# One ring of seven PSUM banks in place of three separate rings in a decoder layer

**Profiler page.** How to read it: one execution, slowest core, us unless ns; L and a number is a source line. 1 busy time by engine, 2 the same in 40 slices (tenths; PEclk the granted TensorE clock), 3 DMA queues, 4 the chain that set the end, 5 groups by cost and what they waited for, 6 DMA issues and landing times.

```text
span 164.0 us, 3418 instructions; the slowest of 8 cores (158.4 to 164.0 us)
## 1 busy us (share of the span) xinstructions
PE 141.2 (86%) x1203; PEld 88.6 (54%) x1217; DVE 113.2 (69%) x316; ACT 99.9 (61%) x207; POOL 44.2 (27%) x89
## 2 busy tenths in 40 slices
PE   6599939089997899899799996999989999887993
PEld 6488827065554565354346443444434554286992
DVE  1529569048997759959698787698997634177682
ACT  3114204324669869994877796698887678733440
POOL 1335800602500054254320703001021032225150
PEclk9959999957999999999999999999999999999999
DMA  4798999990017640535000016000000000000102
GB/s 137 184 207 187 239 257 254 192 205 0 8 39 205 174 168 1 133 89 167 1 4 1 1 35 161 3 2 5 3 0 5 0 0 1 4 0 0 64 4 72
DMA packets 17027, 13.17 MB, mean 80 GB/s; under 512 B 1104, under 2 KB 16336, under 8 KB 16976
## 3 DMA queue, kind: packets, MB, share of 16 engines
q1 hardware_dynamic: 16816, 12.39, 31.6%
q0 software_dynamic: 192, 0.52, 1.3%
HBM read 6.03 MB, written 0.52 MB: 40 GB/s over the span
## 4 chain that ended last, share of the span: by engine, by line
PE 55%; DVE 11%; DMA 10%; ACT 9%; SPq 7%; issue 5%; POOL 1%; ACTq 0%; POOLq 0%
PE pv_ps L722 12%; PE score_ps L706 10%; PE max_ps L697 10%; SPq L310 5%; ACT probs L898 5%; PE side L547 4%; DVE mx L951 4%; DMA w_stage<-w_down_dram 4%; DMA lq<-mT 3%; PE side L602 3%; PE max_ps L602 2%; PE side L568 2%; PE side L525 2%; DMA rows<-x_dram 2%; PE score_ps L710 2%
## 5 line engine op out<-in xcount | busy, mean ns | idle before, releaser
L898 ACT ACTIVATE probs<-score_ps 128x512 f32<-128x512 f32 x104 | 57.0, 597 | 19.2 <-PE score_ps L710 10.6
L951 DVE TENSOR_REDUCE mx<-max_ps 128x1 f32<-128x512 f32 x64 | 40.8, 684 | 6.4 <-PE max_ps L697 6.1
L959 DVE CUSTOM_DVE_ANT_0 max_scratch<-max_ps,max_mask 128x128 bf16<-128x128 f32 (+3 forms) x64 | 27.8, 487 | 11.4 <-PE max_ps L697 10.7
L706 PE MATMUL score_ps<-lq,lk_self 128*128 128x256 bf16 (+1 forms) x96 | 17.0, 265 | 6.3 <-DMA lq<-mT 3.6
L706 PE MATMUL score_ps<-lq,lk_cross 128*128 128x256 bf16 x128 | 20.3, 274 | 0.9 <-ACT probs L898 0.4
L722 PE MATMUL pv_ps<-probs,v_cross 128*32 128x256 f32 x256 | 20.4, 391 | 0.5 <-ACT probs L898 0.3
L697 PE MATMUL max_ps<-lk_cross,lq 128*128 128x512 bf16 x55 | 19.3, 383 | 1.4 <-DMA lq<-parts_q 0.8
L421 POOL CAST mxp<-mx 128x8 bf16<-128x8 f32 x16 | 3.0, 190 | 56.0 <-DVE mx L959 34.7
L697 PE MATMUL max_ps<-lk_self,lq 128*128 128x128 bf16 (+3 forms) x59 | 14.0, 324 | 3.0 <-DMA lk_self<-parts_k 1.6
L706 PEld LDWEIGHTS score_ps<-lq,lk_cross 128*128 128x128 bf16 x128 | 11.1, 98 | 6.7 <-ACT probs L898 3.1
L706 PEld LDWEIGHTS score_ps<-lq,lk_self 128*128 128x128 bf16 x96 | 9.3, 102 | 9.4 <-ACT probs L898 4.3
(11 more groups left out here) (138 smaller groups left out, 250.3 us busy)
## 6 DMA issues: line engine op xcount, KB each, us to landing
lq<-parts_q SPq DMA_DIRECT2D x21, 128.0 KB, 2.9
lk_cross<-w_stage SPq DMA_DIRECT2D x12, 128.0 KB, 2.4
lk_self<-parts_k SPq DMA_DIRECT2D x11, 128.0 KB, 4.6
w_stage<-w_gate_dram SPq DMA_DIRECT2D x1, 768.0 KB, 8.2
w_stage<-w_up_dram SPq DMA_DIRECT2D x1, 768.0 KB, 5.8
w_stage<-w_down_dram SPq DMA_DIRECT2D x1, 768.0 KB, 5.9
rows<-x_dram SPq DMA_DIRECT2D x2, 256.0 KB, 3.2
lq<-lq_rows_dram SPq DMA_DIRECT2D x2, 256.0 KB, 8.5
```

What stands on the lines that cost most here:

```text
L706: last = nc.tensor.matmul(score_ps[n % RING][:, wd * c:wd * c + wd], LK[u][:, GH * g + h, 128 * kt:128 * kt + 128], LQ[:, GH * g + h, q0:q ...
L898: nc.scalar.activation(P[n % P_RING][:, heads[0]:heads[-1] + 1, 0:wd], score_ps[e % RING][:, 0:len(heads) * wd].rearrange("p (h c) -> p h ...
L951: nc.vector.tensor_reduce(mx[j % MAX_AHEAD][:, r - HT * b, heads[0]:heads[0] + 1], ps[:, 0:keys], AX.X, ALU.max).then_inc(s_max, 1)
L959: last = nc.vector.tensor_tensor_reduce(max_scratch[n % 2][:, of], ps[:, of], max_mask[:, T - keys:T], 1.0, -3e38, ALU.add, ALU.max, mx[j ...
```

**Old kernel.**

- times of three executions: 165.3, 178.92, 178.69 us
- span of the profiled execution, slowest core: 164.0 us
- spans of the eight cores: 158.4 to 164.0 us
- TensorE busy: 141.2 us (86%)
- VectorE busy: 113.2 us (69%)
- ScalarE busy: 99.9 us (61%)
- GpSimd busy: 44.2 us (27%)
- 104 exponentials, 128x512: 57.0 us, 597 ns each
- 64 reductions of cross maxima, 128x512: 40.8 us, 684 ns each

**Task.**

```python
def attn(x, Wq, Wk, Wv, Wo):      # self-attention, causal, ALiBi
    q, k, v = (heads(x @ W.T) for W in (Wq, Wk, Wv))
    s = q @ k.T * 16 ** -0.5 - slope[h] * (qpos - kpos)
    return merge(softmax(where(kpos <= qpos, s, -inf)) @ v) @ Wo.T

def xattn(q, ctx):                 # 16 heads, keys and values are ctx
    return merge(softmax(heads(q) @ heads(ctx).T / 4) @ heads(ctx))

def ffn(x, wg, wu, wd):            # integer weights / 127, 768 hidden
    return (silu(x @ wg.T) * (x @ wu.T)) @ wd.T

x = x + attn(layernorm(x), Wq, Wk, Wv, Wo)
x = x + xattn(layernorm(x), ctx)
x = x + ffn(layernorm(x), wg, wu, wd)
```

**Modification.** All banks but `pv_ps` become one ring of seven. A generator lists every fill of a bank in TensorE's order (scores, maxima, side items), and the n-th fill takes bank n mod 7. TensorE's order within a step is now written out as a string (S a score fill, M a maxima fill, W the weighted sum of the step before, B the side items); it spells the order that the loop had, and the tables of side items name the same steps by number. The order of instructions on all engines thus stays as it was.

```diff
-    RING, MAX_RING, P_RING = 2, 3, 3
+    BANKS, P_RING = 7, 3
...
+    ORDER = [
+        "SSMMWMMB", "SMWMB",
+        "SSMMWMMB", "SMMWMMB",
+        "SSMWMMB", "SMWMMB",
...
+        "SSMWMMB", "SSMWMB", "SSMWMMB", "SSWMB",
+        "SSMWMB", "SSWB", "SSMWMMB", "SSWMB",
...
+    ]
...
-    def side_bank(item):
-        if item in BEFORE + AFTER:
-            return BANKED.index(item) % (2 + MAX_RING)
-        return BANKED.index(item) % 2
+    def filled():
+        yield from (item for item in PROLOGUE if item[0] != "warm")
+        for n, step in enumerate(STEPS):
+            fill, ahead, side = iter(range(len(score_fills(*step)))), iter(HOSTED[step]), iter(BESIDE[step])
+            for what in ORDER[n]:
+                if what == "S":
+                    yield ("score", *step, next(fill))
+                elif what == "M":
+                    yield ("max", *next(ahead))
+                elif what == "b":
+                    yield next(side)
+                elif what == "B":
+                    yield from side
+        for item in AFTER:
+            if item[0] != "dn":
+                yield item
+            elif item[1] % HT == 0:
+                yield from (item, ("dn", item[1] + 1))
+
+    FILLED = [what for what in filled() if what[0] not in NO_BANK]
+
+    def bank_of(*what):
+        return FILLED.index(what) % BANKS
...
-        score_ps = [bank(f"score_ps{i}") for i in range(RING)]
-        max_ps = [bank(f"max_ps{i}") for i in range(MAX_RING)]
+        ring = [bank(f"bank{i}") for i in range(BANKS)]
         pv_ps = bank("pv_ps")
-        side_ps = [bank(f"side{i}") for i in range(2)] + max_ps
...
-                at = n % MAX_RING
-                max_banks[at].take((s_max, n + 1))
+                at = bank_of("max", j, i)
+                banks[at].take((s_max, n + 1))
...
-                score_banks[n % RING].take((s_exp, n + 1))
+                at = bank_of("score", j, kt, i)
+                banks[at].take((s_exp, n + 1))
...
-                    ahead = hosted(j, kt)
-                    fills = len(score_fills(j, kt))
-                    for c in range(fills):
-                        scores(j, kt, c)
-                    for k, i in ahead[:len(ahead) // 2]:
-                        max_product(k, i)
-                    if trailing:
-                        weigh(*trailing)
-                    for k, i in ahead[len(ahead) // 2:]:
-                        max_product(k, i)
+                    fill, ahead, side = iter(range(len(score_fills(j, kt)))), iter(hosted(j, kt)), iter(BESIDE[j, kt])
+                    for what in ORDER[STEP_NO[j, kt]]:
+                        if what == "S":
+                            scores(j, kt, next(fill))
+                        elif what == "M":
+                            max_product(*next(ahead))
...
+                        elif trailing:
+                            weigh(*trailing)
```

More of the change, by code:

```diff
@@ L151, in decoder_kernel @@
     for kind, at in SIDE_AT.items():
-        for n, step in enumerate(at):
-            BESIDE[step].append((kind, n))
+        for i, n in enumerate(at):
+            BESIDE[STEPS[n]].append((kind, i))
     AFTER = [("ot", NJ - 1), ("x2", 1), ("gu", 3), ("gu", 4), ("ln3", 1), ("gu", 5), ("dn", 0), ("yt", 1), ("dn", 1)]
@@ L158, in decoder_kernel @@
     NO_BANK = ("wc", "wf", "wz", "any", "vx", "ln2", "x2", "ln3")
-    ITEMS = BEFORE + FIRST + [item for step in STEPS for item in BESIDE.get(step, [])] + AFTER
-    BANKED = [item for item in ITEMS if item[0] not in NO_BANK]
-    def side_bank(item):
-        if item in BEFORE + AFTER:
-            return BANKED.index(item) % (2 + MAX_RING)
-        return BANKED.index(item) % 2
+    ITEMS = [item for item in PROLOGUE if item[0] not in ("max", "warm")] + [item for step in STEPS for item in BESIDE[step]] + AFTER
+    def filled():
[19 more added lines that the diff above has]
+        return FILLED.index(what) % BANKS
     es = ExitStack()
@@ L399, in _ @@
                         send_parts(sp, ("kx", m))
-                if step in LOAD_STEP:
-                    load_ffn(LOAD_STEP[step])
+                if n in LOAD_STEP:
+                    load_ffn(LOAD_STEP[n])
             for r in range(NT):
@@ L519, in _ @@
             pv_bank = Bank()
-            score_banks, max_banks, side_banks = ([Bank() for _ in range(n)] for n in (RING, MAX_RING, 2))
-            side_banks += max_banks
+            banks = [Bank() for _ in range(BANKS)]
             def transposes(to, src, tiles, m):
@@ L528, in half_transposes @@
             def half_transposes(item, src, signal, free):
-                at = side_bank(item)
-                side_banks[at].take(free)
+                at = bank_of(*item)
+                banks[at].take(free)
                 for m in range(KC):
-                    last = transposes(side_ps[at][:, HALF * m:HALF * m + HALF], src, half_tiles(item[1]), m)
+                    last = transposes(ring[at][:, HALF * m:HALF * m + HALF], src, half_tiles(item[1]), m)
                 last.then_inc(signal, 1)
@@ L541, in project @@
             def project(item, w_sb):
-                at, b = side_bank(item), item[1]
-                side_banks[at].take((s_rest, split_no(item) + 1))
+                at, b = bank_of(*item), item[1]
+                banks[at].take((s_rest, split_no(item) + 1))
                 pe.wait_ge(s_xt, b + 1)
@@ L551, in values @@
             def values(item):
-                at, b = side_bank(item), item[1]
-                side_banks[at].take((s_v, b + 1))
+                at, b = bank_of(*item), item[1]
+                banks[at].take((s_v, b + 1))
                 for c, r in enumerate(half_tiles(b)):
                     for k in range(KC):
-                        last = nc.tensor.matmul(side_ps[at][:, D * c:D * c + D], xT[:, k, 128 * r:128 * r + 128], Wv[:, k, :],
+                        last = nc.tensor.matmul(ring[at][:, D * c:D * c + D], xT[:, k, 128 * r:128 * r + 128], Wv[:, k, :],
                                                 start=k == 0, stop=k == KC - 1)
@@ L560, in out_projection @@
             def out_projection(item):
-                at, b = side_bank(item), item[1]
-                side_banks[at].take((s_x1, b + 1))
+                at, b = bank_of(*item), item[1]
+                banks[at].take((s_x1, b + 1))
                 pe.wait_ge(s_at, b + 1)
@@ L572, in max_transposes @@
             def max_transposes(item):
-                at, j = side_bank(item), item[1]
-                side_banks[at].take((s_mt, j + 1))
+                at, j = bank_of(*item), item[1]
+                banks[at].take((s_mt, j + 1))
                 pe.wait_ge(s_mpart, 2 * j + 2)
                 for c in range(HT):
-                    last = nc.tensor.transpose(side_ps[at][:, :].bitcast(bf16)[:, 128 * c:128 * c + 128],
+                    last = nc.tensor.transpose(ring[at][:, :].bitcast(bf16)[:, 128 * c:128 * c + 128],
                                                mxp[:, j % MAX_AHEAD, c, :], ident_b[:, :])
@@ L581, in out_transposes @@
             def out_transposes(item):
-                at, j = side_bank(item), item[1]
-                side_banks[at].take((s_att, j + 1))
+                at, j = bank_of(*item), item[1]
+                banks[at].take((s_att, j + 1))
                 pe.wait_ge(s_pvout, j + 1)
                 for c in range(HT):
-                    last = nc.tensor.transpose(side_ps[at][:, 128 * c:128 * c + 128], pv_sb[:, 128 * c:128 * c + 128], ident[:, :])
+                    last = nc.tensor.transpose(ring[at][:, 128 * c:128 * c + 128], pv_sb[:, 128 * c:128 * c + 128], ident[:, :])
                 last.then_inc(s_ot_ps, 1)
@@ L593, in gate_up @@
             def gate_up(item, low_parts):
-                at, b, i = side_bank(item), item[1] // NHID, item[1] % NHID
-                side_banks[at].take((s_hid, item[1] + 1))
+                at, b, i = bank_of(*item), item[1] // NHID, item[1] % NHID
+                banks[at].take((s_hid, item[1] + 1))
                 terms = GATE_UP[low_parts]
@@ L609, in down @@
                     for item in tiles:
-                        side_banks[side_bank(item)].take((s_y, item[1] + 1))
+                        banks[bank_of(*item)].take((s_y, item[1] + 1))
                 for k in some:
@@ L616, in down @@
                             at = 128 * (item[1] % HT)
-                            last = nc.tensor.matmul(side_ps[side_bank(item)][:, 0:D], hid32[k % 2][:, at:at + 128],
+                            last = nc.tensor.matmul(ring[bank_of(*item)][:, 0:D], hid32[k % 2][:, at:at + 128],
                                                     w_stage[2][:, D * k:D * k + D], start=False, stop=k == NHID - 1)
@@ L624, in down @@
                         at = 128 * (item[1] % HT)
-                        last = passes(side_ps[side_bank(item)][:, 0:D], hid, Wd, (slice(None), k, slice(at, at + 128)),
```

(91 more changed lines are left out.)

100 lines of the change are left out of this document (61 added, 39 removed), and 5 rows, old and new, of the table SIDE_AT.

**Effect.** Slower: a run takes 7.2% more time than it did.

The kernel with the ring took 177.78 us in the median of five executions (176.81 to 178.38), the kernel before 178.69 us (165.3 to 179.72). The comparison gives a ratio of 1.0722, with a 95% interval from 1.0653 to 1.0791: slower by 7 per cent, where 163.0 us was forecast. That ratio can't be read without one fact: it sets executions of the ring in which some cores ran at a granted TensorE clock of 0.82 beside the two executions of the kernel before (165.3 and 165.38 us) whose times leave room for no such core; the profile before, with spans up to 164.0 us, has none.

The account below looks back on a forecast made before the run. TensorE was taken as the limit in the attention steps, with only its bank waits to win: 3.7 + 3.4 = 7.1 us at most. A third, 2.3 us, off 165.3 us gave 163.0 us, between 159.5 and 166.5 us.

Parts of the forecast that it names:

- the time to start from: Whole kernel before the change: the undisturbed 165.3 us, from which the gain of 2.3 us was taken.
- a ceiling of 7.1 us: TensorE's bank waits: at most 3.7 + 3.4 us could be won; a third, 2.3 us, was taken.
- the idle time in front of products (3.7 us): TensorE from 37 us on: 2.9 us stopped at score fills for exponentials and 0.8 us for VectorE.
- 0.10 us for every held weight load: Weight loads held by exponentials (17) and maxima (17): each lays bare about 0.10 us, 3.4 us together.
- a longer lag would stop the weighted sum: Attention steps: a longer ScalarE lag stops the weighted sum, only two score fills and one or two maxima later; no size.
- VectorE's lag would stop maxima fills as soon as before: Maxima fills: a VectorE lag still stops them about as soon as three banks did; no separate size.
- The feared way to a slower kernel: Score fills inherit banks VectorE must drain: 0.2 us in some 15 steps, 3 us, near 166.5 us; slower by over 2%: 0.08.

Follow-up runs that it names:

- separate rings: The kernel before's deal (scores on two banks, maxima three, side items two); without its 40 opening products, 166.40 us in the median.

**Why the prediction was right or wrong.**

The forecast was 163.0 us, from 159.5 to 166.5, and the kernel took 177.78 us.

**The main cause of the measured time is TensorE's clock, not the banks.** At 13 us, ahead of all attention steps, the granted clock fell to 0.81 on both cores of some pairs of neighbours and stayed there through the steps; such cores took about 174 us, the others of the same executions about 160. It falls in about half of the pairs with either deal of banks: 22 of 52 with the ring, 61 of 128 in the kernel before, 13 of 24 with the old deal of banks put back into the changed kernel. It takes one pair of four to make the whole execution slow, so that at 45 per cent a pair only 0.55^4, some 9 in 100, would escape if the pairs fell independently; of 37 executions of the kernel before, four did. Two of these four were among its first five, and the ring had none in five; with more executions the ring had one too, at 163.88 us. The ratio of 1.07 is this draw. The proof is in 40 products that nothing reads and that only keep TensorE busy in the opening: with them left out no pair fell in 72, and the kernels took 166.4 us (separate rings) and 164.1 and 164.2 us (ring). With the first 22 of them kept in the ring, 11 of 28 pairs fell and it took 177.4 us.

**The step that failed** is the choice of the time to start from: 165.3 us, called the undisturbed one, though two of the three times before were 178.92 and 178.69 us. The profile shown had eight undisturbed cores, and its busy times and clock of 1.00 were taken for what the next execution would have. A range about the likely case had to hold the 177 us, and the median before (178.69 us) less the gain would have named it. An undisturbed execution is the exception: 33 of the 37 executions of the kernel before took 176 us or more.

**The total of the gain came out, in part by luck.** The forecast was 2.3 us less at an undisturbed clock, a third of a ceiling of 7.1 us, and the third was a choice. Without the 40 opening products the ring is 166.4 - 164.2 = 2.2 us faster, and full-clock cores with them are 161.6 - 159.8 = 1.8 us shorter. On cores at 0.82 it is half of that, 0.9 us: TensorE is slower there and stands still for only 1.8 us between the first and the last finished weighted sum, where core 1 of the same profile, at the full clock, stands 3.9 us.

**How the sum was made up was off.** It added the idle time in front of products (3.7 us) and 0.10 us for every held weight load. On one core, without the 40 opening products, the stretch from the first to the last finished weighted sum went from 99.96 to 97.95 us, and only 0.4 us of that came from time in which TensorE was shown idle (4.1 to 3.8 us). The other 1.6 us were hidden in busy time (95.82 to 94.18 us for the same 902 products), nearly all of it in the score products (34.2 to 32.8 us): a group of four took 0.87 us behind an exponential that ScalarE was late with, and 0.60 with the ring.

**That a longer lag would stop the weighted sum** was right. Weight loads of the weighted sum held by the exponentials went from 3 holds (1.5 us) to 8 (2.9 us), and TensorE's own stops there from 0.3 to 0.6 us on one core.

**That VectorE's lag would stop maxima fills as soon as before** was wrong as said and right in effect. Their weight loads were held by VectorE 23 times before and 7 times with the ring, but 16 were now held by an exponential whose bank they inherit: 8.9 us in all before, 8.4 us with the ring. With the scores alone put back on two banks, the stretch took 99.4 to 101.1 us on full-clock cores, about as before (100.1 to 101.5), where the ring takes 98.1 to 99.2: without the distance of the score fills little of the gain is left. With the maxima alone put back on three banks it took 100.6 to 101.1 us, but this does not show that the maxima fills matter: scores and side items then had four banks, and TensorE stood 2.8 us in front of score fills, where it stood 1.1 us with the ring. What the maxima add by themselves stays open.

**The feared way to a slower kernel**, score fills stopped by VectorE's backlog, hardly happened: one weight load held for 0.4 us on a full-clock core. It shows with fewer banks. With four for scores and side items a score fill stood 1.0 us for VectorE. A ring of five made the full-clock cores 3.7 us longer, at 163.5 us; on a core at 0.82 one of its score fills stood 0.6 us for VectorE, and its side items stood 2.4 us for ScalarE.

**What to carry to other kernels.**

Before a kernel on eight cores is compared, look at the granted clock of every core in every execution, and compare cores of one clock; a difference of 7 per cent was all draw, and the change's own 1.3 per cent had the other sign. Products that keep TensorE busy at the start can cost more than they save: here they save half a microsecond and bring about a cut of the clock that costs 11 to 13 us in the median (177.8 against 166.4 us with separate rings, 177.4 against 164.2 us with the ring). A ring dealt in the order of the fills gives every fill the slack of all the banks, but also makes it wait for whichever engine drains the bank it inherits, and its worth is read from the distance between two fixed points of the work, since waits inside a group of products count as busy.

**What the runs showed of the hardware.**

- The clock of both cores of a pair (0 and 1, 2 and 3, 4 and 5, 6 and 7) fell together, always: no pair in any of the executions listed by core had one fallen core, and in the one pair that was in between both were (0.90 and 0.89). The fall came between 12 and 14 us in the traces and held through all attention steps (0.79 to 0.81 from 20 to 150 us).
- In the eight traces of kernels with the opening 22 products (the warm-up), 32 pairs, the length of the first projection (eight products) tells which can fall. In 14 pairs one of the two cores took 3.18 to 3.75 us for it, that is wholly or mostly the lower level of 1.2 GHz, and none of them fell. In 18 pairs both took 1.96 to 1.99 us, and 13 fell. Without the 22 products it took 3.40 to 3.75 us on all 24 cores of three traces, and none fell. It fits a limit that is hit when both cores of a pair run their first projections at the upper level together; what in it counts was not tried, nor why 5 of the 18 escaped.
- The windows can give a clock of 1.00 for this first projection at the lower level, so in the first microseconds the length of the products is the safer sign:

```profile
8.00:12.00 4.00, 3.23 (x10) 2.33 (x9) 1.15 (x3) 0.59 (x1) 1.70 (x4) 1.00 1.04 196
```

  This is core 7 without warm-up, with 10 products in 4 us; a core of the ring with warm-up had 17 in the same window. Core 7 of the profile before shows 1.00 there too, with this first projection:

```profile
8.99 3.75 PE L547 MATMUL side<-xT,wq_sb 128*128 128x256 f32 x8 [0.77 <-ACT xT L835]
```

- The Trainium skill (page "TensorE: Matmul & The Clock Gate", Part 1: The HAM clock gate) advises to budget the cut clock for sustained dense products on all cores. With warm-up, the fallen cores bear it out (0.81 through all steps); without it, the 72 pairs in 18 executions of the two kernels ran the same dense steps and none fell, and their three traces show 1.00 from 50 to 150 us.
